# A third weight-slice buffer in two feed-forward stages, and gating computed for all token tiles at once

## The edit

The slice tiles `W2S` and `W2E` get three buffers each in place of two, indexed by a running number over all groups, and each group's end issues the slice for three groups later. The first slices of the FFN no longer wait for the layer-norm statistics. Gating takes the eight sorted values of each of the 16 tiles first and does every other step once, over all 16 tiles. Two unused tiles are gone, and some tiles have moved in memory.

```diff
-        self.W2S = sb("w2s", [128, 2, DC, 128], BF16, OFF_W2S)
+        self.W2S = sb("w2s", [128, 3, DC, 128], BF16, OFF_W2S)
...
-        self.W2E = sb("w2e", [128, 2, DC, 128], BF16, OFF_W2E)
+        self.W2E = sb("w2e", [128, 3, DC, 128], BF16, OFF_W2E)
...
             if q == 0:
-                ge.wait_ge(sT.h, t_stats_a)
-                for m0 in range(2):
+                for m0 in range(3):
...
-                nq, nm = (q, m + 2) if m + 2 < DC else (q + 1, m + 2 - DC)
-                if nq < NQ:
+                ngidx = gidx + 3
+                if ngidx < NQ * DC:
+                    nq, nm = divmod(ngidx, DC)
                     ge.wait_ge(sT.h, t_b[m])
-                    self.cW2S[m % 2].inc(ge.dma_start(
-                        out=self.W2S[:, m % 2, :, :],
+                    self.cW2S[sl].inc(ge.dma_start(
+                        out=self.W2S[:, sl, :, :],
...
         for j in range(16):
-            lt = self.LT[:, j, :]
-            sV.inc(ve.max(self.SRT, lt))
-            ve.wait_ge(sV.h, sV.n)
-            sV.inc(ve.tensor_scalar_mul(self.GS1, self.SRT[:, 0:1], -1.0))
-            se.wait_ge(sV.h, sV.n)
-            sS.inc(se.activation(self.GS3, lt, AF.Exp, bias=self.GS1))
-            sS.inc(se.activation(self.GS2, self.SRT[:, 1:2], AF.Exp, bias=self.GS1))
-            ve.wait_ge(sS.h, sS.n)
-            sV.inc(ve.tensor_scalar_add(self.GS2, self.GS2, 1.0))
-            ve.wait_ge(sV.h, sV.n)
-            sV.inc(ve.reciprocal(self.GS2, self.GS2))
-            sV.inc(ve.tensor_single_scalar(self.GS4, lt, self.SRT[:, 1:2], ALU.is_ge))
-            ve.wait_ge(sV.h, sV.n)
-            sV.inc(ve.tensor_mul(self.CT[:, j, :], self.GS3, self.GS4))
-            ve.wait_ge(sV.h, sV.n)
-            sV.inc(ve.tensor_scalar_mul(self.CT[:, j, :], self.CT[:, j, :], self.GS2))
-            ve.wait_ge(sV.h, sV.n)
+            sV.inc(ve.max(self.SRTB[:, j, :], self.LT[:, j, :]))
+        ve.wait_ge(sV.h, sV.n)
+        m1b = self.SRTB[:, :, 0:1].broadcast_to([128, 16, 8])
+        m2b = self.SRTB[:, :, 1:2].broadcast_to([128, 16, 8])
+        sV.inc(ve.tensor_sub(self.EX8, self.LT, m1b))
+        sV.inc(ve.tensor_tensor(self.IND, self.LT, m2b, ALU.is_ge))
+        sV.inc(ve.tensor_sub(self.GS2C, self.SRTB[:, :, 1], self.SRTB[:, :, 0]))
+        se.wait_ge(sV.h, sV.n)
+        sS.inc(se.activation(self.EX8, self.EX8, AF.Exp))
+        sS.inc(se.activation(self.GS2C, self.GS2C, AF.Exp))
+        ve.wait_ge(sS.h, sS.n)
+        sV.inc(ve.tensor_scalar_add(self.GS2C, self.GS2C, 1.0))
+        ve.wait_ge(sV.h, sV.n)
+        sV.inc(ve.reciprocal(self.GS2C, self.GS2C))
+        ve.wait_ge(sV.h, sV.n)
+        sV.inc(ve.tensor_mul(self.CT, self.EX8, self.IND))
+        ve.wait_ge(sV.h, sV.n)
+        sV.inc(ve.tensor_mul(self.CT, self.CT,
+                             self.GS2C.unsqueeze(2).broadcast_to([128, 16, 8])))
+        ve.wait_ge(sV.h, sV.n)
...
         def w2_dma(e, m):
-            self.cW2E[m % 2].inc(ge.dma_start(
-                out=self.W2E[:, m % 2, :, :],
+            sl = (e * DC + m) % 3
+            self.cW2E[sl].inc(ge.dma_start(
+                out=self.W2E[:, sl, :, :],
...
         w2_dma(0, 0)
         w2_dma(0, 1)
+        w2_dma(0, 2)
...
-                t_w2read[m % 2] = sT.n
-                ne, nm = (e, m + 2) if m + 2 < DC else (e + 1, m + 2 - DC)
-                if ne < E:
-                    ge.wait_ge(sT.h, t_w2read[m % 2])
+                t_w2read[sl] = sT.n
+                t_this = sT.n
+                ngidx = gidx + 3
+                if ngidx < E * DC:
+                    ne, nm = divmod(ngidx, DC)
+                    ge.wait_ge(sT.h, t_this)
                     w2_dma(ne, nm)
```

More of the change, by code:

```diff
@@ L48 @@
 OFF_W1QA = SBUF_BYTES - 16384
-OFF_STB = SBUF_BASE + 180224
+OFF_STB = SBUF_BASE + 182272
 OFF_STB2 = OFF_STB + 4096
-OFF_LNR = OFF_STB2 + 4096
+OFF_TM = OFF_STB2 + 4096
+OFF_SRTB = OFF_TM + 1024
+OFF_EX8 = OFF_SRTB + 512
+OFF_IND = OFF_EX8 + 512
+OFF_GS2C = OFF_IND + 512
 OFF_ROWA = PHASE
@@ L179, in __init__ @@
         self.SEL8 = sb("sel8_s", [8, 1024], BF16, OFF_SEL)
-        self.TMASK = sb("tmask_s", [128, 4, 128], BF16, OFF_LNR + 3072)
+        self.TMASK = sb("tmask_s", [128, 4, 128], BF16, OFF_TM)
+        self.SRTB = sb("srtb_s", [128, 16, 8], F32, OFF_SRTB)
+        self.EX8 = sb("ex8_s", [128, 16, 8], F32, OFF_EX8)
+        self.IND = sb("ind_s", [128, 16, 8], F32, OFF_IND)
+        self.GS2C = sb("gs2c_s", [128, 16], F32, OFF_GS2C)
         self.CBC = sb("cb", [128, T], BF16, OFF_CB)
         self.SGB = sb("sgb", [128, 2, TT], BF16, OFF_SG)
-        self.W2E = sb("w2e", [128, 2, DC, 128], BF16, OFF_W2E)
+        self.W2E = sb("w2e", [128, 3, DC, 128], BF16, OFF_W2E)
         self.ROW2A = sb("row2a", [1, T], F32, OFF_ROW2A)
@@ L215, in __init__ @@
         self.STB2 = sb("stb2_s", [128, 4, 512], BF16, OFF_STB2)
-        self.LNR = sb("lnr_s", [65, 2, 256], F32, OFF_LNR)
-        self.ONED = sb("oned_s", [65, 256], F32, OFF_LNR + 2048)
         self.EPS1 = sb("eps1_s", [1, 1], F32, VEC["eps1"])
@@ L240, in __init__ @@
         self.cW1B = Ctr(nc, "c_w1b")
-        self.cW2S = [Ctr(nc, "c_w2s0"), Ctr(nc, "c_w2s1")]
+        self.cW2S = [Ctr(nc, "c_w2s0"), Ctr(nc, "c_w2s1"), Ctr(nc, "c_w2s2")]
         self.cSRC2 = Ctr(nc, "c_src2")
@@ L245, in __init__ @@
         self.cOUT = [Ctr(nc, "c_out0"), Ctr(nc, "c_out1")]
-        self.cW2E = [Ctr(nc, "c_w2e0"), Ctr(nc, "c_w2e1")]
+        self.cW2E = [Ctr(nc, "c_w2e0"), Ctr(nc, "c_w2e1"), Ctr(nc, "c_w2e2")]
         self.build()
@@ L305, in prologue @@
         ve.memset(self.ONESR[64:65, :], 1.0)
-        ve.memset(self.ONED[64:65, :], 1.0)
         ve.memset(self.ONESF, 1.0)
@@ L637, in lna_ffn @@
         v_bev = [0, 0]
-        t_w2read = [0, 0]
+        t_w2read = [0, 0, 0]
         for q in range(NQ):
@@ L686, in lna_ffn @@
                 bk = (m % 2) * 4
-                te.wait_ge(self.cW2S[m % 2].h, self.cW2S[m % 2].n)
+                gidx = q * DC + m
+                sl = gidx % 3
+                te.wait_ge(self.cW2S[sl].h, self.cW2S[sl].n)
                 te.wait_ge(sS.h, s_hq[DC - 1])
@@ L693, in lna_ffn @@
                     for tt in range(NTT):
-                        mm = te.matmul(PS[:, bk + tt, :], self.W2S[:, m % 2, hc, :],
+                        mm = te.matmul(PS[:, bk + tt, :], self.W2S[:, sl, hc, :],
                                        HQ[:, hc, TT * tt:TT * (tt + 1)],
@@ L954, in moe @@
                 bk = (m % 2) * 4
-                te.wait_ge(self.cW2E[m % 2].h, self.cW2E[m % 2].n)
+                gidx = e * DC + m
+                sl = gidx % 3
+                te.wait_ge(self.cW2E[sl].h, self.cW2E[sl].n)
                 if m >= 2 or e > 0:
@@ L960, in moe @@
                     for tt in range(NTT):
-                        mm = te.matmul(PS[:, bk + tt, :], self.W2E[:, m % 2, dffc, :],
+                        mm = te.matmul(PS[:, bk + tt, :], self.W2E[:, sl, dffc, :],
                                        self.ABF[:, dffc, TT * tt:TT * (tt + 1)],
@@ L964, in moe @@
                 sT.inc(mm)
-                t_w2read[m % 2] = sT.n
-                ne, nm = (e, m + 2) if m + 2 < DC else (e + 1, m + 2 - DC)
-                if ne < E:
-                    ge.wait_ge(sT.h, t_w2read[m % 2])
+                t_w2read[sl] = sT.n
+                t_this = sT.n
[3 more added lines that the diff above has]
+                    ge.wait_ge(sT.h, t_this)
                     w2_dma(ne, nm)
-                ve.wait_ge(sT.h, t_w2read[m % 2])
+                ve.wait_ge(sT.h, t_this)
                 ev = None
```

## What the kernel has to compute

```python
x = src
x = layernorm(x + attn_block(x))   # attn_block: windowed attention, LN, relu(x@W1)@W2, LN
# _moe(x, Wg, bg, w1, w2), E = 8, K = 2, DIM = 1024, DFF = 2048
logits = t @ Wg.T + bg
probs = softmax(logits)
topw, topi = top_k(probs, 2)
topw = topw / sum(topw)
combine = sum(one_hot(topi, E) * topw[..., None], axis=1)
for w1e, w2e, ce in zip(w1, w2, combine.T):
    gate, up = split(t @ w1e.T, 2)
    acc = acc + ce[:, None] * ((silu(gate) * up) @ w2e.T)
x = layernorm(x + acc)
```

## Baseline

| | |
|---|---|
| time, median of 2 runs | 3334.99 us (3332.5 to 3337.48) |
| profiled execution, its own time | 3326.93 us |
| span in the profile (slowest core) | 3325.9 us |
| spans of the eight cores | 3285.9 to 3325.9 us |
| TensorE busy | 2437.2 us (73%) |
| VectorE busy | 1238.6 us (37%) |
| ScalarE busy | 597.8 us (18%) |
| mean granted TensorE clock | 0.910 of full speed |
| experts' down projection (L961), busy | 474.2 us, idle before it 117.6 us |
| slice loads `w2e` (64), median from issue to landing | 4.6 us |
| first-weight loads `w1e` (8), median from issue to landing | 29.4 us |

### Profiler output for the unedited kernel

How to read it: one execution, slowest core, us unless ns; L and a number is a source line. 1 busy time by engine, 2 the same in 40 slices (tenths; PEclk the granted TensorE clock), 3 DMA queues, 4 the chain that set the end, 5 groups by cost and what they waited for, 6 DMA issues and landing times.

```text
span 3325.9 us, 29423 instructions; the slowest of 8 cores (3285.9 to 3325.9 us)
## 1 busy us (share of the span) xinstructions
PE 2437.2 (73%) x10399; PEld 1098.2 (33%) x10564; DVE 1238.6 (37%) x1905; ACT 597.8 (18%) x836; POOL 95.6 (3%) x113
## 2 busy tenths in 40 slices
PE   0677777647999993335878788788887887878883
PEld 0344444312444441112333333333333333333331
DVE  0677777762210227751222222222222223222236
ACT  0344444333012114320101001001010010100102
POOL 0000000000000000000000000000000000000000
PEclk9999999967999996667989999899898999989996
DMA  9000000020412222004050320411404105032022
GB/s 205 1 1 1 1 1 1 1 32 0 51 16 36 25 35 86 0 0 57 1 73 3 50 27 1 67 10 19 58 1 60 16 1 76 0 57 20 1 19 101
DMA packets 121437, 100.71 MB, mean 30 GB/s; under 512 B 102856, under 2 KB 104904, under 8 KB 118224
## 3 DMA queue, kind: packets, MB, share of 16 engines
q0 software_dynamic: 113360, 72.36, 17.0%
q1 hardware_dynamic: 7936, 26.47, 2.4%
HBM read 162.78 MB, written 8.39 MB: 51 GB/s over the span
## 4 chain that ended last, share of the span: by engine, by line
PE 57%; DVE 11%; DMA 5%; issue 4%; ACT 3%; DVEq 0%; ACTq 0%; POOLq 0%; SPq 0%
PE ps L915 13%; PE ps L925 13%; PE ps L961 13%; PE ps L694 7%; PE ps L672 7%; DMA w2e<-mw 4%; DVE abf L939 3%; PE ps L561 1%; ACT sgb L935 1%; DVE abf L942 1%; DVE y L600 1%; PE ps L563 1%; DMA w1e<-mw 1%; PE ps L590 1%; PE ps L592 1%
## 5 line engine op out<-in xcount | busy, mean ns | idle before, releaser
L915 PE MATMUL ps<-x1bf,w1e 128*128 128x512 bf16 x2005 | 497.3, 397 | 204.0 <-ACT sgb L935 140.5
L961 PE MATMUL ps<-abf,w2e 128*128 128x512 bf16 x2007 | 474.2, 398 | 117.6 <-DMA w2e<-mw 73.8
L939 DVE TENSOR_TENSOR abf<-sgb,ps 128x512 bf16<-128x512 bf16 x256 | 174.4, 681 | 847.6 <-PE ps L925 847.1
L925 PE MATMUL ps<-x1bf,w1e 128*128 128x512 bf16 x2008 | 450.4, 379 | 2.1
L935 ACT ACTIVATE sgb<-ps 128x512 bf16<-128x512 f32 x256 | 145.9, 596 | 1538.1 <-PE ps L915 1049.6
L915 PEld LDWEIGHTS ps<-x1bf,w1e 128*128 128x128 bf16 x2048 | 203.6, 101 | 489.5 <-issue 287.5
L961 PEld LDWEIGHTS ps<-abf,w2e 128*128 128x128 bf16 x2048 | 207.1, 102 | 384.7 <-issue 165.7
L974 DVE TENSOR_TENSOR y<-y,ps 128x512 f32<-128x512 f32 x256 | 158.7, 681 | 416.4 <-PE ps L961 416.4
L925 PEld LDWEIGHTS ps<-x1bf,w1e 128*128 128x128 bf16 x2048 | 200.4, 98 | 241.6
L414 ACT ACTIVATE esb<-ps,negm_s 128x1536 bf16<-128x1536 f32 x128 | 197.0, 1540 | 429.1 <-PE ps L402 429.1
L694 PE MATMUL ps<-hq,w2s 128*128 128x512 bf16 x1004 | 222.6, 381 | 11.8 <-ACT hq L680 10.6
(11 more groups left out here) (118 smaller groups left out, 1369.0 us busy)
## 6 DMA issues: line engine op xcount, KB each, us to landing
w1e<-mw POOLq DMA_DIRECT2D x8, 4096.0 KB, 29.4
w2e<-mw POOLq DMA_DIRECT2D x64, 256.0 KB, 4.6
y<-srcT SPq DMA_DIRECT2D x1, 8192.0 KB, 57.3
w2s<-w POOLq DMA_DIRECT2D x32, 256.0 KB, 4.5
src<-srcT SPq DMA_DIRECT2D x1, 8192.0 KB, 27.8
outT<-ostg SPq DMA_DIRECT2D x8, 1024.0 KB, 3.9
srcb<-srcT POOLq DMA_DIRECT2D x1, 5120.0 KB, 63.0
w1qa<-w POOLq DMA_DIRECT2D x2, 2048.0 KB, 48.0
```

Source lines behind the costliest of these rows:

```text
L915: mm = te.matmul(PS[:, tt, :], self.W1EB[:, dc, 128 * jj:128 * (jj + 1)], self.X1BF[:, dc, TT * tt:TT * (tt + 1)], start=(dc == 0), stop=( ...
L925: mm = te.matmul(PS[:, 4 + tt, :], self.W1EB[:, dc, 1024 + 128 * jj:1024 + 128 * (jj + 1)], self.X1BF[:, dc, TT * tt:TT * (tt + 1)], start ...
L939: sV.inc(ve.tensor_mul(self.ABF[:, jj, TT * tt:TT * (tt + 1)], self.SGB[:, kb, :], PS[:, 4 + tt, :]))
L961: mm = te.matmul(PS[:, bk + tt, :], self.W2E[:, m % 2, dffc, :], self.ABF[:, dffc, TT * tt:TT * (tt + 1)], start=(dffc == 0), stop=(dffc = ...
```

## On the chip

New time over old: 0.9706, so faster.

The kernel after the change takes 3233.05 us (median of 11 runs), the kernel before 3331.63 us (median of 10 runs; the 3334.99 us of the page before are two of them). The ratio is 0.9706, 95% interval 0.9681 to 0.9731: 2.9% faster, about 98 us. Each median is over all its runs, some of them slowed by a die at a lower clock; the ratio leaves those out, here and in the experiments, and so is not the quotient of the two medians. The profiled execution took 3231.33 us, its spans by core are 3187.4 to 3230.2 us, and the slowest core's span went from 3325.9 to 3230.2 us. They are two different cores: core 2 before the change, core 4 after it.

What follows compares the result with a forecast made beforehand. TensorE was taken to set the time, standing still for expert weight slices and gating weights. The gains add to 81 us: 3335 - 48 - 33 = 3254 us, range 3238 to 3280.

Steps and rivals of the forecast that it cites:

- clock term: TensorE, behind its stops: a shorter stop may leave the granted clock higher afterwards; counted as nothing.
- Two stops of TensorE set the time: TensorE sets the time and stands still for expert weight slices, 73.8 us in seven waits, and gating weights, 39.2 us.
- The slice is late because a 4 MB load is ahead of it in the queue: Experts: group 2's slice, issued at 1681.62, lands behind the next expert's 4 MB first-weights load, issued at 1667.25.
- Each of seven waits shrinks by one group, 6.9 us, and 3.6 stay: Expert slice waits, mean 10.5 us: the third buffer takes 6.9 us off each, about 3.6 stay; 48 us less.
- The gating falls to about 6.5 us: TensorE's wait for gating weights: batching all 16 tiles gives 6.5 us in place of 39.2, so 33 us less.
- The third FFN slice gains nothing: First FFN: the third buffer gains nothing, since TensorE's waits view shows no wait for its slices.
- The adverse case: Within 2% (0.25): group 3's slice lands later, or TensorE's clock drops; half of the 48 us lost gives 3278 us.

## Review

### Why the prediction came out wrong: the right causes, and a clock term counted as nothing

The main cause of the measured gain: TensorE's seven stops for a late slice of down-projection weights are shorter by about one group of matmuls each, and the granted clock no longer falls behind most of them. On the slowest core that is 49.6 us of idle time and 14.5 us of busy time, 64 of about 98 us (in the mean over the eight cores 43.8 and 14.8 us). The other 34.7 us are the gating. The forecast was 81 us less and 3254 us with a range of 3238 to 3280; 3233.05 us were measured, ratio 0.9706.

- **Two stops of TensorE set the time: right.** It waited 73.8 us for slices and 39.2 us for the gating, and what these waits lost came off the time, as far as the intervals tell. With the third expert slice alone the kernel took 3272.82 us against 3329.09 (ratio 0.9864, 0.9813 to 0.9916), with the gating alone 3291.52 (0.9902, 0.9862 to 0.9941). In the mean of eight cores the spans fell by 56.7 us with the one and 41.5 with the other, and by 96.5 with the whole change.
- **The slice is late because a 4 MB load is ahead of it in the queue: right.** With those loads left out and two buffers kept, no wait for a slice was left and the idle time of the down projection was 41 us, nearly all for VectorE. The Trainium skill, DMA: Bandwidth & Descriptors, section Two DMAs through the same engine are not ordered, says that descriptors of one queue of an engine start in order; the trace agrees, since the 256 KB slices land in 4.6 us by the median and those behind a big load in up to 31.7 us.
- **Each of seven waits shrinks by one group, 6.9 us, and 3.6 stay: right, though the close number is partly luck.** Forecast 48 us less; the idle time before the down projection of the slowest core fell by 49.6 us. What stayed there is 24.6 us in seven stops, 3.5 each. But these are two different cores: core 2, the slowest before, kept 9.3 us of its 73.8, and core 4, the slowest after, had only 42.3 to lose. In the mean over the eight cores the slice waits went from 53.4 to 9.6 us, 6.3 us off each of seven. A wait shorter than a group can't lose a whole group: 19 of the 56 waits on the eight cores were, and taking off 6.9 us or the whole wait, whichever is less, gives 6.4. The profile of the slowest core put three of the seven stops that stayed (8.3 us) down to VectorE's addition, but with a fourth slice buffer, which changes nothing for the PSUM banks, they were gone.
- **A shorter stop gives nothing back in clock: this is the step that failed.** The forecast named the term and set it to nothing, without a reason. It measured 14.5 us: busy time of the down projection 474.2 to 459.7 us on the slowest core, 475.1 to 460.3 us in the mean of eight. On the slowest core before, behind stops of 9.2 to 12.6 us, the granted clock was 0.71 to 0.86 for 10 us, and each of the seven stops cost 1.4 to 2.9 us more in slow matmuls; on the slowest core after, behind stops of 2.4 to 4.0 us, it was 1.00. The one stop of 6.5 us left there still had the price, 2.6 us. Over all eight cores, before the change 56 stops of 3.5 to 12.6 us were all followed by a lower clock, and after it 3 of 33 were, those of 3.7, 5.1 and 6.5 us; that is 2.2 us for each stop spared. The third slice buffer alone did the same without the rest of the change (busy 475.1 to 461.4 us). The length is not all: stops of 2.9 to 4.0 us went either way, 9 of 16 with the clock at 1.00 and 7 with 0.73 to 0.86. So that most of the shortened stops were spared could not be counted on.
- **The clock follows the stop and not the load's traffic.** That is shown by the run without the 4 MB loads: the clock was 0.78 to 0.83 behind the stop of 5 us for VectorE with nothing being loaded, and in the kernel after the change, from 10 us behind that stop on, it was 1.00 while a load had the DMA share at 1.03. The Trainium skill, TensorE: Matmul & The Clock Gate, section The HAM clock gate, says that the array's clock is held at half rate until activity releases it; the trace agrees, as the matmuls right behind the long stops are the slow ones.
- **What could have been known of this.** The size of the price could have been read in the trace of the kernel before: 188 matmuls took 43.7 us behind a stop of 11.5 us, with the clock at 0.80 in their first 10.5 us and at 1.00 after. That stops of 3.6 us would be spared it could not be read from late slices there, since no such stop before the change was followed by a full clock.
- **The gating falls to about 6.5 us: right in kind, 2 us too high.** It is 4.5 us. Sixteen maxima that don't wait for each other took 1.19 us in place of the 3 us assumed: 0.074 us each, where one followed by a wait shows 0.17 us.
- **The third FFN slice gains nothing: right by the trace.** TensorE waits for no FFN slice before or after, and the idle time of that stage went from 11.8 to 11.7 us. It was not run alone.
- **The range ended too high.** 81 us forecast and 14.5 + 1.7 + 1.6 us for the clock, the gating and the waits give 98.8 us. The sum also started from 3335 us, the median of two runs, where ten have 3331.63; that is 3 of the 21 us between 3254 and 3233.05. The lower end of 3238 allowed for 16 us more than the sum, and the clock term alone is nearly as large.
- **The adverse case did not come.** It had the first late slice, now that of group 3, landing later than the old one, or a lower clock once TensorE stops less. The big loads took 28.9 us by the median against 29.4 before, and the mean granted clock rose from 0.910 to 0.924 on the slowest cores.

### What to carry to other kernels

A small load that queues behind a large one is late by what the large one has left; the remedy is to have it in memory before the large one is issued, and the gain is counted in units of the work that one more buffer covers, with the wait itself as the most that can go. Price a stop of TensorE with the slow matmuls behind it: compare the matmuls right after the stop with those 10 us later, and look at what clock follows the shorter stops of the same kernel, on all cores and not only on the slowest. Steps over a few values each, in a loop with waits between two engines, cost their count and not their size: 39.2 us became 4.5 when they were done once.

### What the hardware showed that was not expected

- The price of a stop did not grow with its length. Of the 185 stops for a late slice, all 57 under 2.9 us were followed by a granted clock of 1.00 for 10 us, all 112 of 4.2 us or more by 0.70 to 0.87, with a stop of 12.6 us (0.86) no worse than one of 4.2 us (0.83). Of the 16 in between 9 had 1.00 and 7 had 0.73 to 0.86: with the third slice alone one of 2.90 us was followed by 0.86 on core 7, and one of 3.15 us by 1.00 on core 4. The stop of 4.9 to 5.5 us ahead of the stage was followed by 0.74 to 0.84 all 384 times that it occurs, on every core of all six kernels.
- The same stop was worse on some cores than on others: the seven slice waits before the change came to 38.7 us on one core and 73.8 us on the slowest one. The mean over the cores of idle time in that stage fell by 43.8 us, and on the slowest by 49.6. In both kernels the slowest core was the one that waited longest, and it was not the same one.
- With no slice wait left, the busy time of the gate projection was also lower: 495.3 us in the mean of eight cores with four slices, 499.3 us without the big loads, against 504.2 before and 503.5 after the change. No run here isolates why.
- The profile named VectorE's addition for stops that were waits for a load. Their lengths were 2.67, 2.81 and 2.85 us after the change and 0.91 to 2.90 us with the slice alone; with a fourth slice buffer they were gone. Why the profile named the addition is not shown.
